# Start-up loads split over two queues in order of need, waits for single operands, and one silu moved to the next item

### Which function is being tuned?

```python
xr = x.reshape(4, 1024, 8, 128)
h = jnp.einsum('btel,elf->btef', xr, W1) + b1          # 8 groups, 128 -> 512
h = jax.nn.gelu(h, approximate=False)
y = jnp.einsum('btef,efl->btel', h, W2) + b2           # 512 -> 128
y = y.reshape(4, 1024, 1024)
eo = jax.nn.silu(emb) @ emb_W + emb_b
scale, shift = jnp.split(eo[:, None, :], 2, axis=-1)
hn = _layernorm(y, ln_g, ln_b) * (1.0 + scale) + shift
proj = jax.nn.silu(hn) @ out_W + out_b
return x + proj                                        # all float32
```

### What was edited?

- Start: the first half of x of item 0, the 384 remaining columns of W1 and the vectors go out on SyncE's queue; chunk 0 of W1, the second half of x and W2 on ScalarE's. Item 1's x and the second weight load are issued only when the second half of x has landed.
- The 384 columns of W1 are rounded by ScalarE (before: VectorE); VectorE still makes their lo.
- The first product of chunk 1 waits for the rounded columns only; its matmuls with the lo weights wait for those. The wait for the split W2 moves from before the first chunk's products to before the first second product.
- The second of the two warm-up matmuls has 384 columns in place of 512.
- Pair 0: silu of the first half moves from chunk (29, 2) to (30, 0) on VectorE; the rounding of the halves from (30, 1) and (30, 2) to (30, 2) and (31, 0) on ScalarE; their rests from (30, 2) and (31, 0) to (31, 0) and (31, 1) on VectorE.

```diff
--- before.py
+++ after.py
@@ -262,10 +262,11 @@
             def load_res(q):
                 sp.dma_start(res[:, q % 4], x_rows[q]).then_inc(res_landed[q % 4], 16)
 
-            for h in range(2):
-                part = slice(h * BANK, (h + 1) * BANK)
-                sp.dma_start(xT_raw[:, 0, part], xT[0, 0, :, part]).then_inc(x0_landed[h], 16)
+
+            sp.dma_start(xT_raw[:, 0, 0:BANK], xT[0, 0, :, 0:BANK]).then_inc(x0_landed[0], 16)
+            sp.dma_start(wraw[:, 0, P:FF], W1[0, :, P:FF]).then_inc(w1_landed, 16)
             sp.dma_start(cols[:], vectors).then_inc(vec_landed, 16)
+            sp.wait_ge(x0_landed[1], 16)
             load_x(1)
             load_raw(1)
             for n in range(N):
@@ -370,7 +371,7 @@
         @block.scalar
         def _(act):
             act.dma_start(wraw[:, 0, 0:P], W1[0, :, 0:P]).then_inc(w0_landed, 16)
-            act.dma_start(wraw[:, 0, P:FF], W1[0, :, P:FF]).then_inc(w1_landed, 16)
+            act.dma_start(xT_raw[:, 0, BANK:TA], xT[0, 0, :, BANK:TA]).then_inc(x0_landed[1], 16)
             act.dma_start(wraw[:, 0, FF:2 * FF].rearrange("p (c l) -> p c l", c=C),
                           W2[0].rearrange("(c p) l -> p c l", p=P)).then_inc(w2_landed, 16)
             nc.scalar.preload_act_table(ACT.Gelu)
@@ -433,6 +434,8 @@
                 part = slice(h * BANK, (h + 1) * BANK)
                 act.wait_ge(x0_landed[h], 16)
                 nc.scalar.copy(xT_hi[:, 0, part], xT_raw[:, 0, part]).then_inc(xhi_done if h else x0_hi, 1)
+            act.wait_ge(w1_landed, 16)
+            nc.scalar.copy(W[:, 0, W1_HI, P:FF], wraw[:, 0, P:FF]).then_inc(w_rounded, 1)
             act.wait_ge(vec_landed, 16)
             gelu(0)
             gelu(1)
@@ -462,9 +465,9 @@
                     tanh_y0(0)
                 if (n, c) == (30, 0):
                     tanh_y0(1)
-                if (n, c) == (30, 1):
+                if (n, c) == (30, 2):
                     round_y0(0)
-                if (n, c) == (30, 2):
+                if (n, c) == (31, 0):
                     round_y0(1)
                 if c == C - 1 and n < N - 1:
                     stage_y(n)
@@ -518,13 +521,15 @@
             dve.wait_ge(w0_rounded, 1)
             nc.vector.tensor_tensor(W[:, 0, W1_LO, 0:P], wraw[:, 0, 0:P], W[:, 0, W1_HI, 0:P].bitcast(F32),
                                     ALU.subtract).then_inc(w0_split, 1)
-            for h in range(2):
+
+            def rest_x0(h):
                 part = slice(h * BANK, (h + 1) * BANK)
                 dve.wait_ge(xhi_done if h else x0_hi, 1)
                 nc.vector.tensor_tensor(xT_lo[:, 0, part], xT_raw[:, 0, part], xT_hi[:, 0, part].bitcast(F32),
                                         ALU.subtract).then_inc(xlo_done if h else x0_lo, 1)
-            dve.wait_ge(w1_landed, 16)
-            nc.vector.tensor_copy(W[:, 0, W1_HI, P:FF], wraw[:, 0, P:FF]).then_inc(w_rounded, 1)
+
+            rest_x0(0)
+            rest_x0(1)
             dve.wait_ge(w_rounded, 1)
             nc.vector.tensor_tensor(W[:, 0, W1_LO, P:FF], wraw[:, 0, P:FF], W[:, 0, W1_HI, P:FF].bitcast(F32),
                                     ALU.subtract).then_inc(w_split, 1)
@@ -699,13 +704,13 @@
                     halve_y0(1)
                 if (n, c) == (29, 1):
                     var_sum_rest(1)
-                if (n, c) == (29, 2):
+                if (n, c) == (30, 0):
                     silu_y0(0)
                 if (n, c) == (30, 1):
                     silu_y0(1)
-                if (n, c) == (30, 2):
+                if (n, c) == (31, 0):
                     rest_s(0, 0)
-                if (n, c) == (31, 0):
+                if (n, c) == (31, 1):
                     rest_s(0, 1)
 
             def finish(q):
@@ -750,6 +755,8 @@
                 if m >= 2:
                     pe.wait_ge(gelu_done, m - 1)
                 for k, (w, v) in enumerate(((W1_HI, xT_hi), (W1_LO, xT_hi), (W1_HI, xT_lo))):
+                    if m == 1 and k == 1:
+                        pe.wait_ge(w_split, 1)
                     if k == 2 and low_part is not None:
                         pe.wait_ge(xlo_done, low_part)
                     for h in range(2):
@@ -807,8 +814,8 @@
 
 
             pe.wait_ge(emb_copied, 1)
-            for j in range(2):
-                nc.tensor.matmul(psum[:, 7], emb_rows[:, 0:P], emb_rows[:], start=True, stop=True)
+            for width in (BANK, 3 * P):
+                nc.tensor.matmul(psum[:, 7, 0:width], emb_rows[:, 0:P], emb_rows[:, 0:width], start=True, stop=True)
 
             for k, h in ((0, 0), (1, 0), (0, 1), (1, 1), (2, 0), (2, 1)):
                 w, v = ((W1_HI, xT_hi), (W1_LO, xT_hi), (W1_HI, xT_lo))[k]
@@ -824,9 +831,8 @@
                 mm = nc.tensor.matmul(ring(0)[:, half], W[:, 0, w, 0:P], v[:, 0, half],
                                       start=(k == 0), stop=(k == 2))
             mm.then_inc(s1_done, 1)
-            pe.wait_ge(w_split, 1)
+            pe.wait_ge(w_rounded, 1)
             first(1)
-            pe.wait_ge(w_split, 2)
             for m in range(M):
                 n, c = divmod(m, C)
                 if c == 2 and n in EMB_ITEM:
@@ -851,6 +857,8 @@
                     pe.wait_ge(gelu_done, M - 1)
                     pe.wait_ge(slo_done, 1)
                     project(0, 0)
+                if m == 0:
+                    pe.wait_ge(w_split, 2)
                 second(m)
 
             def project_pieces(q):
```

### What did one profiled run look like?

One profiled execution on the slowest core, in us unless ns is written; L12 is line 12 of the kernel. 1 busy time (PEld: TensorE's weight loads), 2 busy tenths in 40 slices (PEclk: granted clock), 3 DMA queues, 4 the chain that ended last, 5 costly groups with the idle time before them and its releaser, 6 DMA issues.

```text
span 714.4 us, 8202 instructions
## 1 busy us (share of the span) xinstructions
PE 710.0 (99%) x3168; PEld 581.7 (81%) x3168; DVE 524.6 (73%) x558; ACT 451.5 (63%) x493; POOL 96.6 (14%) x70
## 2 busy tenths in 40 slices
PE   9999999999999999999999999999999999999998
PEld 6888878888788888888888888888888888888887
DVE  6887878898767779889976868667677676687511
ACT  6787767778677788898873565454555454655500
POOL 0000000000000010200112332321322322322100
DMA  5377444763413723223079666667575676665531
GB/s 179 111 244 261 127 143 171 269 226 107 141 59 118 244 80 119 89 88 119 29 277 260 204 202 171 183 206 216 175 212 163 188 225 191 192 176 133 163 117 60
DMA packets 47367, 118.56 MB, mean 166 GB/s; under 512 B 3680, under 2 KB 24672, under 8 KB 44256
## 3 DMA queue, kind: packets, MB, share of 16 engines
q1 hardware_dynamic: 41904, 100.73, 41.0%
q0 software_dynamic: 4608, 16.78, 11.9%
q10 hardware_dynamic: 816, 0.52, 0.2%
HBM read 67.69 MB, written 33.55 MB: 142 GB/s over the span
## 4 chain that ended last, share of the span: by engine, by line
PE 97%; DVE 1%; ACT 1%; DMA 1%; issue 0%; SPq 0%; ACTq 0%
PE psum L803 47%; PE psum L773 24%; PE psum L757 24%; PE psum L862 2%; PE psum L784 1%; DMA xT_raw<-in_xT 1%; DVE g_lo L547 0%; ACT g_hi L394 0%; DVE yb L633 0%; DVE xT_lo L535 0%; ACT xT_hi L380 0%; ACT g_raw L388 0%; DVE xT_lo L524 0%; ACT xT_hi L435 0%; DVE g_hi L545 0%
## 5 line engine op out<-in xcount | busy, mean ns | idle before, releaser
L547 DVE TENSOR_TENSOR g_lo<-g_raw,g_hi 128x1024 fp32r<-128x1024 f32 x128 | 158.5, 1239 | 62.8 <-ACT g_hi L394 60.4
L388 ACT ACTIVATE g_raw<-psum,cols 128x1024 f32<-128x1024 f32 x128 | 142.8, 1116 | 60.5 <-PE psum L757 50.5
L803 PE MATMUL psum<-oW_hi,s_lo 128*128 128x512 f32 x496 | 152.8, 389 | 0.0
L803 PE MATMUL psum<-oW_hi,s_hi 128*128 128x512 f32 x496 | 152.8, 389 | 0.0
L803 PE MATMUL psum<-oW_lo,s_hi 128*128 128x512 f32 x496 | 152.7, 389 | 0.0
L773 PE MATMUL psum<-g_hi,W 128*128 128x512 f32 x512 | 137.0, 389 | 0.0
L757 PE MATMUL psum<-xT_hi,W 128*128 128x512 f32 x508 | 136.3, 390 | 0.1
L757 PEld LDWEIGHTS psum<-xT_hi,W 128*128 128x128 f32 x508 | 95.1, 188 | 21.8 <-issue 1.7
L714 DVE TENSOR_TENSOR res<-psum,res 128x1024 f32<-128x1024 f32 x31 | 37.9, 1224 | 101.4 <-PE psum L803 95.0
L773 PEld LDWEIGHTS psum<-g_hi,W 128*128 128x128 f32 x512 | 96.1, 188 | 20.0 <-DVE g_hi L545 0.2
L803 PEld LDWEIGHTS psum<-oW_hi,s_hi 128*128 128x128 f32 x496 | 93.1, 188 | 19.4
(11 more groups left out here) (78 smaller groups left out, 589.2 us busy)
## 6 DMA issues: line engine op xcount, KB each, us to landing
y_scratch<-y_stage SPq DMA_DIRECT2D x32, 512.0 KB, 3.1
yb<-y_scratch SPq DMA_DIRECT2D x16, 1024.0 KB, 4.8
res<-in_x SPq DMA_DIRECT2D x32, 512.0 KB, 6.1
res<-out_b_all POOLq DMA_DIRECT2D x32, 512.0 KB, 4.5
xT_raw<-in_xT SPq DMA_DIRECT2D x31, 512.0 KB, 4.5
out<-res SPq DMA_DIRECT2D x31, 512.0 KB, 4.1
emb_raw<-in_emb_W SPq DMA_DIRECT2D x8, 1024.0 KB, 7.2
wraw<-in_out_W SPq DMA_DIRECT2D x16, 256.0 KB, 5.1
```

The costliest lines, as they stand in the source:

```text
L388: nc.scalar.activation(g_raw[:, m % 2], ring(m), ACT.Gelu, bias=cols[:, R_B1 + k:R_B1 + k + 1]).then_inc(gelu_done, 1)
L547: nc.vector.tensor_tensor(g_lo[:, m % 2], g_raw[:, m % 2], g_hi[:, m % 2].bitcast(F32), ALU.subtract).then_inc(glo_done, 1)
L803: mm = nc.tensor.matmul(proj(q)[:, half], v[:, g, cut], w[:, g, half], start=(g == 0 and k == 0), stop=(g == G - 1 and k == 2))
```

### How fast was the old version?

| | |
|---|---|
| time, median of three runs | 717.99 us (716.09 to 718.11) |
| the profiled execution's own time | 716.24 us |
| its span | 714.4 us |
| TensorE (PE) busy | 710.0 us, 99% of the span |
| weight loads (PEld) | 581.7 us, 81% |
| VectorE (DVE) | 524.6 us, 73% |
| ScalarE (ACT) | 451.5 us, 63% |
| share of TensorE in the chain that ended last | 97% |
| granted clock of TensorE, mean | 1.0 |

### Faster or slower?

Change in run time: -0.21%.

The kernel after takes 715.85 us (median of 18 executions, 715.44 to 716.32) against 717.06 us before (18 executions, 715.95 to 720.57). The measured ratio is 0.9979, with a 95% interval of 0.9970 to 0.9989, which is 1.5 us (0.8 to 2.2 us) of 717. It is not the ratio of the two medians, which lie 1.2 us apart; the two means lie 1.5 us apart, since two executions of before took over 720 us. The scatter fell too, to 0.9 us from 4.6 us.

A forecast was written before the change was run, and what follows sets the result against it. TensorE was taken to set the time, with groups of six matmuls in 1.37 us; 1.1 us at the start plus 0.4 us at item 29 gave 1.5 us, so 716.5 or 715.9 us, taken as 716.2 us, range 714.5 to 717.6 us.

The forecast's parts named there:

- The term at item 29: End of item 29: moving the silu off VectorE's path to the next rounding removes a 0.37 us loss; gain about 0.4 us.
- the term at the start: Kernel start: the second half of x lands earlier and the chain to chunk 1 shortens; gain 1.1 us.
- lands near 4.6 us: Start: the second half of x, on the other queue with large loads held back, lands near 4.6 us, against 5.20 us.
- Chunk 1 begins near 6.4 us: Start: with x's second lo ready near 6.05 us, its two matmuls let chunk 1 begin near 6.4 us, against 7.48 us.
- The fallback of 0.7 us: Start: gain of 0.7 us instead of 1.1 us if the second half of x still lands at 5.20 us.
- Everything behind it moves up with it: After the start: all work behind chunk 1 moves earlier along with it, for the start gain of 1.1 us.
- The shorter warm-up adds nothing of its own: Start: shortening the warm-up contributes no gain by itself.
- The feared losses: Late item 1 x stalls chunk 2's gelu; later pair 0 rests delay the next pair's load and normalisation; about 2 us each.
- The 720.5 us given for this case: Strongest slower case: both losses occur and the gains are kept, 720.5 us; slower by over 0.3% was given 0.04.

### Why was the prediction right in its number and wrong in its reason at the start?

The prediction was 716.2 us, made of 1.1 us gained at the start (an earlier second half of x, a shorter chain to chunk 1) and 0.4 us gained at the end of item 29, 1.5 us in all. Measured were 715.85 us and 1.5 us (0.8 to 2.2 us), or 1.2 us by the medians. The term at item 29 was right as argued; the term at the start came out near its size by luck, since another wait than the one it priced was removed.

The main cause of the gain: in the kernel before, the load of W2 of the first group shares the DMA engines with 1 MB of loads for later, and lands anywhere from 5.9 to 7.5 us after its issue in the traces taken. TensorE waited for its split (the rounded part and the rest of W2) before it started the third chunk (chunk 2), though that chunk's first product doesn't read it. In an execution of 717.24 us, close to the median, W2 was split at 9.80 us and TensorE started the third chunk at 9.85 us, where it could have gone on at about 9.0 us; in one of 717.76 us, with only the warm-up shortened, it started at 10.40 us. Holding the later loads back until the second half of x has landed was enough by itself: W2 landed after 4.5 us and the kernel took 716.28 us against 717.78 us (ratio 0.9987, 0.9978 to 0.9996, or 0.9 us). So was moving the wait to the first matmul that reads W2, with the loads as before: 716.32 us (0.9985, 0.9976 to 0.9994). The kernel with the whole start part, and without the part at item 29, took 716.10 us against 717.27 us (0.9985, 0.9976 to 0.9993), a gain no larger than either within the intervals.

Point by point:

- The second half of x, on the other queue and with the large loads held back, "lands near 4.6 us": wrong. It landed at 5.1 to 5.2 us in three traces. On the queue of the first half it landed between 4.9 and 5.3 us in five, and at 4.89 us with only the later loads held back, so the move to the other queue brought nothing. The Trainium skill, in "DMA: Bandwidth & Descriptors", section "Issuing engines are not separate DMA queues", says that transfers issued by different engines run on the same 16 DMA engines and interleave, and that issuing from several only saves the time of issue. The landings above agree with that.
- "Chunk 1 begins near 6.4 us", in place of 7.48 us: wrong. It began at 7.62 us in the trace of after (7.48 us before) and at 6.84 us with the full warm-up put back. The step that failed took the steady 1.37 us of six matmuls for a stretch in which matmuls can start 0.43 us apart; in the trace of after the last operand of chunk 0, the rest (lo) of the second half of x, was ready at 6.48 us, and the last matmul of chunk 0 started at 7.26 us. The shorter chain of casts was real, and TensorE could not use it there; in the trace where the matmuls were 0.23 us apart by then, it gave 0.64 us. The fallback of 0.7 us, for a half that still lands at 5.20 us, is close to this, though by the prediction's own steps (lo ready at 6.56 us, then about 0.35 us of matmuls) it would have been near 0.6 us.
- "Everything behind it moves up with it": wrong in part. Of those 0.64 us, 0.43 us were left when chunk 4 started. The gelu of chunk 0 starts when chunk 0 is done, whenever chunk 1 starts, and chunk 2 started 0.05 to 0.06 us behind the end of this gelu in all three traces of kernels with the whole start part.
- The prediction let TensorE's wait for the split W2 pass unseen, since the one trace it read was of an execution of 716.24 us, when the median of the same kernel was 717.99 us of three executions (717.06 us of 18). In that execution W2 came in time. The gap of 1.75 us between the two numbers stood in the table of the kernel before and was a question that went unasked. A second trace of the same kernel, at 717.24 us, shows the wait.
- "The shorter warm-up adds nothing of its own": right within what can be measured. Alone it gave 717.14 us against 717.27 us (ratio 0.9995, 0.9986 to 1.0003).
- The silu moved out of the way of the rounding at the end of item 29, for 0.4 us: right. The groups of six matmuls start 1.36 us apart where it was 1.74 us, and with these operations put back the pause returns (1.83 us). The trace gives 0.38 us, and two kernels of one series that differ by this part and the warm-up gave 0.37 us (716.10 against 715.73 us).
- The feared losses (about 2 us from item 1's x landing late, about 2 us from the later rests of pair 0) did not come: item 1's x landed in time though held back, and TensorE's groups in items 0 and 1 follow each other 1.36 to 1.5 us apart; the later rests of pair 0 (until 363.9 us) delayed no matmul. The 720.5 us given for this case is 4 us on top of 716.5 us; on top of the forecast of 716.2 us it would be 720.2 us.

What was not tried: holding back only one of the two later loads, and the other parts of the start (queue order, waits for single operands, the W1 rounding on ScalarE) each alone. That they add nothing is inferred from the equal ratios, to within some 0.9 us.

### What carries over to other kernels?

When the profiled execution is faster than the median of the same kernel by as much as the effect in question, its chain of waits is not that of the usual execution: take a second trace before pricing anything. A wait belongs directly before the first instruction that reads the operand, and loads that are not needed soon belong behind those that are; here each of the two alone cured the same wait, so their gains must not be added. A chain of waits at a kernel's start has to be priced at TensorE's rate there, not at its steady rate, and followed past the first matmul it frees: the next operand may come from a chain that did not move.

### What did the runs show of the hardware?

- A load of 256 KB took 5.9, 6.8, 7.0 and 7.5 us from issue to landing in four traces with the same loads around it, and 4.4 to 4.5 us in four with the 1 MB of later loads held back. The Trainium skill, in "DMA: Bandwidth & Descriptors", section "Queues, rings and completion order", states that each DMA engine goes round its queues packet by packet; loads of SyncE's queue that slow one of ScalarE's agree with that, though no run here shows the order of the packets.
- TensorE started its first matmuls at the rate of 1.2 GHz (0.43 us for 512 columns) and went to 0.23 us at a moment that differed between executions. With the full warm-up the matmuls were 0.23 us apart from 5.92 us on in one trace (only the later loads held back) and from 6.11 us on in another (the kernel after), but 0.43 us apart up to 7.58 us in a third (the kernel before); with the shorter one, from 6.30 us on in one (the kernel before) and 0.43 us apart up to 7.26 us in another (the kernel after). The granted clock of the profile reads 1.00 at the start in the traces of after with either warm-up, so the rate there is read from the starts of the matmuls. Between those two the start of chunk 1 differs by 0.8 us, and so do the spans.
